# Fifty-four extra TensorE instructions ahead of the first score products of an attention kernel

**Trace summary.** One profiled execution on the slowest core, in us unless ns is written; L12 is line 12 of the kernel. 1 busy time (PEld: TensorE's weight loads), 2 busy tenths in 40 slices (PEclk: granted clock), 3 DMA queues, 4 the chain that ended last, 5 costly groups with the idle time before them and its releaser, 6 DMA issues.

```text
span 648.3 us, 13219 instructions
## 1 busy us (share of the span) xinstructions
PE 597.9 (92%) x3970; PEld 504.9 (78%) x3970; DVE 524.1 (81%) x1142; ACT 482.8 (74%) x1104; POOL 317.8 (49%) x169
## 2 busy tenths in 40 slices
PE   2269999999999999999999999999999999999964
PEld 2257888887888888888888888888888888887853
DVE  6747888787888888788887888788887878789886
ACT  2248788787878788787878788787878788786821
POOL 2407455380917455381918455381818365470330
PEclk9769999999999999999999999999999999999985
DMA  5372836546372835546372836546472826544002
GB/s 161 81 183 61 197 76 133 124 95 160 72 166 63 195 76 131 123 100 152 80 163 57 199 72 137 122 104 143 92 159 49 207 65 144 120 106 94 1 1 65
DMA packets 42312, 73.37 MB, mean 113 GB/s; under 512 B 6960, under 2 KB 13360, under 8 KB 42288
## 3 DMA queue, kind: packets, MB, share of 16 engines
q1 hardware_dynamic: 41424, 71.85, 48.2%
q10 hardware_dynamic: 864, 1.22, 0.5%
HBM read 4.89 MB, written 1.05 MB: 9 GB/s over the span
## 4 chain that ended last, share of the span: by engine, by line
PE 75%; DMA 7%; SPq 6%; DVE 4%; POOL 4%; issue 2%; ACT 2%; POOLq 0%; ACTq 0%; DVEq 0%
PE ring_ps L994 17%; PE s_ps L949 11%; PE s_ps L950 9%; PE o_ps L962 9%; PE o_ps L963 8%; PE ring_ps L975 6%; DMA k_st<-qk_pair 6%; PE ring_ps L928 4%; SPq L391 3%; PE ring_ps L921 2%; PE s_ps L952 2%; PE ring_ps L923 2%; PE ring_ps L922 2%; SPq L387 2%; POOL qk_pair L476 1%
## 5 line engine op out<-in xcount | busy, mean ns | idle before, releaser
L732 DVE TENSOR_REDUCE neg_max<-s_ps 128x1 f32<-128x128 f32 (+7 forms) x256 | 192.8, 753 | 56.9 <-PE s_ps L952 55.7
L758 DVE TENSOR_TENSOR pt_lo<-ring_ps,pt_hi 128x512 fp32r<-128x512 f32 (+3 forms) x384 | 204.6, 552 | 29.3 <-ACT pt_hi L590 22.7
L590 ACT ACTIVATE pt_hi<-ring_ps 128x512 fp32r<-128x512 f32 (+3 forms) x384 | 180.9, 490 | 61.3 <-PE ring_ps L994 56.6
L574 ACT ACTIVATE p<-s_ps,neg_max 128x128 f32<-128x128 f32 (+7 forms) x256 | 189.9, 742 | 29.3 <-DVE neg_max L732 29.2
L472 POOL TENSOR_TENSOR qk<-qk,cos_s 128x1024 f32<-128x1024 f32 x30 | 71.9, 2397 | 222.4 <-DMA qk_swap<-qk 222.4
L994 PE MATMUL ring_ps<-ident,p 128*128 128x128 f32 x1152 | 176.4, 274 | 1.7 <-DVE pt_lo L758 1.5
L949 PE MATMUL s_ps<-k_st,q_st 128*128 128x512 f32 (+1 forms) x384 | 153.7, 400 | 20.1 <-DMA k_st<-qk_pair 19.0
L962 PE MATMUL o_ps<-pt_hi,v_st 128*128 128x512 f32 (+2 forms) x384 | 148.3, 392 | 0.0
L994 PEld LDWEIGHTS ring_ps<-ident,p 128*128 128x128 f32 x1152 | 130.6, 141 | 12.5 <-DVE pt_lo L758 1.7
L950 PE MATMUL s_ps<-k_st,q_st 128*128 128x512 f32 (+1 forms) x384 | 134.6, 358 | 0.0
L963 PE MATMUL o_ps<-pt_lo,v_st 128*128 128x512 f32 (+2 forms) x384 | 129.1, 347 | 0.0
(11 more groups left out here) (88 smaller groups left out, 540.1 us busy)
## 6 DMA issues: line engine op xcount, KB each, us to landing
k_st<-qk_pair SPq DMA_DIRECT2D x128, 256.0 KB, 3.7
qk_swap<-qk SPq DMA_DIRECT2D x128, 128.0 KB, 2.3
q_st<-qk_pair SPq DMA_DIRECT2D x128, 128.0 KB, 3.5
w_qkv<-in_qkv_wT SPq DMA_DIRECT2D x8, 192.0 KB, 2.4
y<-in_x SPq DMA_DIRECT2D x4, 256.0 KB, 7.3
w_out<-in_out_wT SPq DMA_DIRECT2D x16, 64.0 KB, 2.3
out_y<-y SPq DMA_DIRECT2D x1, 1024.0 KB, 5.1
cos_s<-in_cos ACTq DMA_DIRECT2D x1, 512.0 KB, 4.9
```

What stands on the lines that cost most here:

```text
L574: nc.scalar.activation(probs[c][:, o:o + w], s_cols(u, j)[:, 0:w], ACT.Exp, bias=neg_max[:, 4 * u + j:4 * u + j + 1], accum_out=row_sum[:, ...
L590: nc.scalar.activation(pt_hi[c][:, o + pad:o + w], bank(item)[:, 0:w - pad], ACT.Copy).then_inc(pt_hi_ready, 1)
L732: nc.vector.tensor_reduce(neg_max[:, 4 * u + j:4 * u + j + 1], s_cols(u, j)[:, 0:w], AX.X, ALU.max, negate=True).then_inc(max_ready, 1)
L758: nc.vector.tensor_tensor(pt_lo[c][:, o + pad:o + w], bank(item)[:, 0:w - pad], pt_hi[c][:, o + pad:o + w], ALU.subtract).then_inc(pt_spli ...
```

**Starting point.**

| | before |
|---|---|
| time, median of 3 | 650.82 us |
| lowest and highest | 649.8 and 651.27 us |
| span of the profiled execution | 648.3 us |
| its mean granted TensorE clock | 0.969 |
| PE (TensorE matmul) busy | 597.9 us, 92% |
| PEld (its weight loads) busy | 504.9 us, 78% |
| DVE busy | 524.1 us, 81% |
| ACT busy | 482.8 us, 74% |
| POOL (GpSimd) busy | 317.8 us, 49% |

**Reference program.**

```python
def _L0_attn_ref(x, qkv_w, out_w):
    b, t, d = x.shape                                   # 2, 1024, 128
    q, k, v = jnp.split(jnp.einsum('btd,ed->bte', x, qkv_w), 3, axis=-1)   # to 16 heads of 64
    q = q * cos + _rotate_half(q) * sin
    k = k * cos + _rotate_half(k) * sin
    scores = jnp.einsum('bhqd,bhkd->bhqk', q, k) * DH ** (-0.5)
    scores = jnp.where(causal[None, None], scores, -jnp.inf)
    attn = jax.nn.softmax(scores, axis=-1)
    out = jnp.einsum('bhqk,bhkd->bhqd', attn, v)
    return jnp.einsum('bte,de->btd', out.transpose(0, 2, 1, 3).reshape(b, t, H * DH), out_w)

x = x + _L0_attn_ref(_layernorm(x), L0_attn_qkv_w, L0_attn_out_w)
x = x + _L0_ffn_ref(_layernorm(x), ...)                 # gate, top 2 of 8 experts, capacity
```

**Patch.** A function `keep_clock` is added to TensorE's program and called once, after the last projection of the filling stage and ahead of the first scores. It waits until the constants are ready (a wait that stood behind it before) and then issues matmuls and transposes on data that are already in SBUF: whole 128x128 float32 products, pairs of products that use the lower and the upper 64 rows or columns of the array, pairs and single products in fp32r, float32 transposes and a few bf16 products. They write to `o_ps` and to a bank of `s_ps`, and nothing reads what they write. No other engine's program changes, and no semaphore is signalled.

```diff
+            def keep_clock():
+                w, m = w_qkv, xnT
+                lower_half, upper_half = slice(0, 64), slice(64, 128)
+                other = s_ps[:, 1, 0:512]
+
+                def whole(n):
+                    nc.tensor.matmul(o_ps[:, 0:n], w[:, 0:P], m[:, 0:n], start=True, stop=True)
+                def rows_pair(n):
+                    nc.tensor.matmul(o_ps[:, 0:n], w[lower_half, 0:P], m[lower_half, 0:n], start=True, stop=True)
+                    nc.tensor.matmul(other[:, 0:n], w[upper_half, 0:P], m[upper_half, 0:n], start=True, stop=True)
+                def columns_pair(n):
+                    nc.tensor.matmul(o_ps[lower_half, 0:n], w[:, 0:64], m[:, 0:n], start=True, stop=True)
+                    nc.tensor.matmul(o_ps[upper_half, 0:n], w[:, 64:128], m[:, 512:512 + n], start=True, stop=True)
+                def rounded_pair(n):
+                    nc.tensor.matmul(o_ps[:, 0:n], w_hi[lower_half, 0:P], xnT_hi[lower_half, 0:n], start=True, stop=True)
+                    nc.tensor.matmul(other[:, 0:n], w_hi[upper_half, 0:P], xnT_hi[upper_half, 0:n], start=True, stop=True)
+                def rounded(n):
+                    nc.tensor.matmul(o_ps[:, 0:n], w_hi[:, 0:P], xnT_hi[:, 0:n], start=True, stop=True)
+                def turn():
+                    nc.tensor.transpose(other[:, 0:P], ident[:, :], ident[:, :])
+
+                pe.wait_ge(const_ready, 7)
+                for n in (512, 512):
+                    whole(n)
+                for n in (512, 512, 512):
+                    rows_pair(n)
+                for n in (512, 512, 512):
+                    columns_pair(n)
+                for n in (512, 512, 512):
+                    rounded_pair(n)
+                for n in (128, 128, 128, 128, 384, 384, 384):
+                    rounded(n)
+                for n in (128, 128, 128):
+                    turn()
+                    rows_pair(n)
+                    turn()
+                    columns_pair(n)
+                for n in range(3):
+                    turn()
+                    nc.tensor.matmul(o_ps[:, 0:P], ident_b[:, :], mask[:, :], start=True, stop=True)
+                    turn()
 ...
             for x in range(2, 4):
                 fill(("J", x))
             fill(("V", 1))
+            keep_clock()
             pe.wait_ge(load_gate, 16)
             pe.wait_ge(const_ready, 7)
             for j in range(4):
                 scores(0, 0, 0, j, True)
             taken(0, 0, ("J", J_STEP - 1))
             taken(0, 0, ("V", 1))
             for g in range(2, 4):
                 turn_xn(g, ring_ps[:, g - 2, :], False)
             scores(0, 0, 1, 0, False)
             run(pe, step)
```

**Predicted.** The DMA chain was taken to set the start of unit 1's scores, and busy TensorE to bound the kernel at 45 to 46 us. Gains and costs summed to 0, with 0.2 us for shifts: 651.0 us, range 649.3 to 653.0.

**After the run.** Slower: a run takes 0.57% more time than it did.

The changed kernel took 654.58 us (median; 653.52 to 655.69) against 650.77 us (649.8 to 651.27): a ratio of 1.0057, with a 95% interval of 1.0041 to 1.0073, 3.8 us slower. In a second comparison the same kernel took 652.89 us against 650.69, a ratio of 1.0038 (1.0024 to 1.0052), 2.2 us slower. It is slower in both; the size lies between 2 and 4 us. The profiled execution took 653.52 us, its span is 651.7 us (648.3 before), its mean granted clock 0.982 (0.969 before).

The account below looks back on a forecast made before the run.

Parts of the forecast that it names:

- the filler is off the path: Filling stage: TensorE idles 14.53 us, then 1.63 us more, for spreads whose DMA chain the added instructions neither touch nor shorten.
- the loss or gain must lie near the gap: After the idle gap: the only part on the path is the half-clock stretch after 45 us, some 3.4 us.
- the pairs overlap: In the filler: some pairs' products at least overlap, giving 11 to 12 us, ending near 33; otherwise about 19 us.
- the low clock after 45 us stays or moves a little: Behind the gap: TensorE idles again before the scores; shifting the half-clock stretch to 43 us could cost up to 0.9 us.
- the gain was bounded by 1.7 us at the most: Half-clock stretch after 45 us: at most 1.7 us to win; filler ending at 38 to 39.5 us would give 649.2 us.

Follow-up runs that it names:

- sixteen whole products: The changed kernel with the filler's body replaced by 16 whole float32 products of 512 columns, 64 instructions with weight loads: 650.95 us, ratio 1.0000.

**Why the prediction was wrong.**

The main cause of the measured outcome is that the 160 added instructions (matmuls with their weight loads) shift the points at which TensorE's instructions are fetched. Two fetches of 16,384 bytes, at 77.8 and 115.1 us instead of 74.7 and 109.2, now meet the spread of keys that unit 1's first scores wait for, in the second and in the third step. The second of these transfers takes 5.08 instead of 3.97 us, because one of its parts lands 1.12 us behind the rest, and TensorE waits 1.13 and 1.19 us, which is 2.0 us of lag in a loss of 3.4 us in the profiles. With the filler replaced by 80 short products, also 160 instructions but hardly any work, both waits were there and the kernel took 652.03 us; with 128 of them, 256 instructions, the fetches were back in place and it took 650.55 us. With the filler itself cut a little and padded to 256 instructions it took 651.56 us, against 652.89 in the repetition of the changed kernel. So 160 instead of 256 instructions cost 1.5 us with short work and 1.3 us with long work, in medians.

- **That the filler is off the path because the DMA chain sets the start of the scores, and the added instructions don't touch that chain.** This is the step that failed, and with it the time: 651.0 us was forecast, with 653.0 as the upper bound, and 654.58 measured (652.89 in the repetition). TensorE's program has DMA traffic of its own, the fetches, and a fetch can delay a spread that it meets: the transfer of keys took 1.11 us more. The profile before showed the queue, with 12 packets and 0.1% of the engines' time, and that share hid it: a single packet is about 1 us of one engine, and the scores wait for all 64 parts of a spread, of which one was late. The rule on blocks is stated in the Trainium skill, "Runtime: NRT & Kernel Launch", section "Instruction fetch mechanics": the instruction memory is refilled in blocks of 16 KiB, 256 instructions, by a DMA queue that the sequencer drives itself. The traces agree: packets of 16,384 bytes, and their places up to 127 us return within about 1.2 us when 256 instructions are added. The same section of the Trainium skill also holds that this fetching is hidden behind the sequencer's work; for TensorE's own progress nothing here speaks against that, but it was not hidden from the data transfers beside it.
- **That the loss or gain must lie near the gap.** Wrong with the step above: at 50 us the lag was 0.55 us, and the large steps came at 81 and 118 us, in code that the change does not touch.
- **That the pairs overlap.** Right: the two products of a pair start 0.01 us apart, and a 512-column float32 pair takes 0.86 us, the time of one whole product (0.9 was forecast). The Trainium skill says so in "TensorE: Matmul & The Clock Gate", section "Part 3: Packing small matmuls — row/col tiling", where products on separate tiles of the array run at once; the trace agrees for row and for column halves. The length was under-sized all the same: 14.2 us measured against 11 to 12. The term that was too small is the alternating small instructions: a round of two transposes and two 128-column pairs took 1.31 us (31.71 to 33.02), of which the forecast's 0.28 accounts for 0.56 in the two pairs. It changed nothing, as the filler still ended 1.5 us ahead of the first scores.
- **That the low clock after 45 us stays or moves a little, for at most 0.9 us of cost.** Right. In the first profile it stayed (full until 44.8 us, half until 48.2, against 44.8 and 48.3 before). In the profile of the repetition, and with sixteen whole products, the clock was at 1.2 GHz from 41.5 to 48.3 us, where the kernel before had 2.4 GHz from 41.4 to 44.8: TensorE did its first scores faster, idled 4 us instead of 1.6 ahead of unit 1's, and ran the 1.4 us of work before 44.8 at half speed. That is the shift that was priced. With sixteen whole products unit 1's scores began as before (43.17 against 43.13 us) and the lag at 49 us was 0.63 us, which is its cost in that profile. The mean granted clock of the other executions points the same way: the changed kernel took 653.52 and 653.91 us at 0.982, and 655.25 and 655.69 at 0.980. So a part of the 3.8 us of the first comparison goes with the clock; the stretches of those executions were not recorded.
- **That the gain was bounded by 1.7 us at the most, with the filler ending between 38 and 39.5 us.** Not tried; no kernel here ended its filler there.

What stays open is the rest. The two waits explain 2.0 us of lag in a profile; the changed kernel lost 3.8 us at first and 2.2 us in the repetition. With 160 instructions the long filler took 0.9 us more than the short one (652.89 and 652.03, each beside its own runs of the kernel before, 650.69 and 650.79), and with 256 instructions 1.0 us more (651.56 and 650.55); sixteen whole products cost nothing (650.95). So the long mixed filler seems to have a cost of its own of about 1 us, and its cause is not shown. The clock's stretch at 41.5 us was there with the sixteen whole products too; the fetch near 30 us is a weak candidate, as moving it to 26.3 us did not lower the median (652.88 against 652.89); and the half-array pairs are not cleared, as no run has them alone. The 0.6 us between the padded filler and the sixteen whole products is not clear of noise, as their intervals overlap (1.0001 to 1.0021 and 0.9988 to 1.0012).

**What to carry to other kernels.**

Adding or removing instructions on an engine moves all its later instruction fetches, and a kernel whose critical waits are for transfers just in time can lose 1 us at a spot where a fetch meets such a transfer; look at the instruction queue's packets against the transfers that the critical engine waits for, not at their share of the span. If code has to be added ahead, compare versions that differ only in the count of cheap instructions: a whole block (256 here) left the later fetches in place and cost nothing, and 64 instructions for the same 14 us of work cost nothing either. Filling an idle gap for the clock's sake pays only if the clock in the stretch behind it is really kept: in every profile here it fell to 1.2 GHz at a point between 41.5 and 44.8 us, and rose again between 46.1 and 48.3.

**What the runs showed of the hardware.**

- A fetch of TensorE's instructions is one packet of 16,384 bytes and takes 0.88 to 1.65 us of one DMA engine, beside spread packets of 2,048 bytes that take about 0.16 us.
- In the loop over the middle pairs of heads the traces show fetches only in its first round: in the kernel before, none between 179.7 and 554.6 us. The large steps of the lag are all in the part ahead of that.
- A fetch can also hold up the issue of a transfer: SyncE's two query issues took 2.21 instead of 1.15 us around the fetch at 30.4 us. The kernel before has a milder case of its own, a key issue of 1.89 instead of 1.28 us at the fetch of 74.7 us, and there TensorE hardly waited (its scores began at 79.33 us, 0.09 us after it was free).
- Not each meeting costs a wait. In the changed kernel the fetch at 150.5 us falls on the key issue for unit 1's scores of the fourth step, which takes 2.23 instead of 1.27 us, and TensorE waits 0.37 us there, against 0.51 before.
